# Attention and expert layer: the Reciprocal two steps later, all gathers behind the barrier, turned rows in two buffers

## What was changed

The inversion of an odd group's second half moves from step 5 to step 7 of the next group, its store from 6 to 8, its spreading from 8 to 9, its use from 10 to the last, 11. Tile 0 is gathered behind the barrier with the others; the wait for the stored rows goes to SyncE, ahead of the barrier. `XNT` gets two buffers, taken in turn, and its reuse waits for the products of two tiles before. At the start TensorE does the first half of up(0), turn_x(1), then the second half.

```diff
@@ -742,6 +740,8 @@
                 sp.dma_start(W1s[:, :, e * F:(e + 1) * F], w1_v[e]).then_inc(w1_in, 16)
             for e in range(SOON + 2, E - 1):
                 load_w2(sp, W2s, w2_v, w2_in, e)
+            for k in range(RX):
+                sp.wait_ge(x1_out[k], 16 * (NQD // RX))
 
         MADE = 15
 
@@ -912,7 +912,7 @@
             dve.wait_ge(sl_ready, 1)
             then(dve.tensor_scalar(tok, slp[:, 0:NS], -1.0, float(NTOK), ALU.mult, ALU.add))
             dve.scalar_tensor_tensor(out=IDX[:, :], in0=slp[:, NS:2 * NS], scalar=-float(P), in1=tok,
-                                     op0=ALU.mult, op1=ALU.add).then_inc(idx_ready, 1)
+                                     op0=ALU.mult, op1=ALU.add)
 
         block = ctx.enter_context(nc.Block())
 
@@ -1179,7 +1179,7 @@
                             .then_inc(wp_step, 1)
                     if s == C0 + 6 and n % 2:
                         inverse(n, 0)
-                    if s == 5 and n and n % 2 == 0:
+                    if s == 7 and n and n % 2 == 0:
                         inverse(n - 1, 1)
             route_vector(dve, 0, 1)
             inverse(NB - 1, 1)
@@ -1253,15 +1253,11 @@
                             third(b + 1, name, R1[0:rows_of(name), :])
                     if s == 1 and n and n % 2 == 0:
                         normalise(n - 1, 0)
-                    if s == 10 and n and n % 2 == 0:
+                    if s == LAST and n and n % 2 == 0:
                         normalise(n - 1, 1)
             normalise(NB - 1, 0)
             route_masks(pool)
             normalise(NB - 1, 1)
-            for k in range(RX):
-                pool.wait_ge(x1_out[k], 16 * (NQD // RX))
-            pool.wait_ge(idx_ready, 1)
-            gather_first(pool, Y, x1_rows, IDX, first_x, 0)
 
         @block.sync
         def _(sp):
@@ -1355,9 +1351,9 @@
                         store_den(n, 0)
                     if n % 2 and s == C0 + 8:
                         spread_den(n, 0)
-                    if n and n % 2 == 0 and s == 6:
+                    if n and n % 2 == 0 and s == 8:
                         store_den(n - 1, 1)
-                    if n and n % 2 == 0 and s == 8:
+                    if n and n % 2 == 0 and s == 9:
                         spread_den(n - 1, 1)
             send_out(NB - 1, 1)
             sp.wait_ge(st_ready, NU * NB)
@@ -1381,7 +1377,7 @@
         XG = sb("XG", [P, D])
         X1, XF = Y[:, 0:RING * D], Y[:, RING * D:2 * RING * D]
         XN = sb("XNf", [P, D])
-        XNT = sb("XNT", [P, DC, P])
+        XNT = sb("XNT", [P, 2 * DC * P])
         WS = LT[:, 0:DC * F].rearrange("p (c f) -> p c f", c=DC)
         HT = [LT[:, DC * F + k * F:DC * F + (k + 1) * F].rearrange("p (f t) -> p f t", f=FC) for k in range(2)]
         z0 = sb("z0", [P, D])
@@ -1481,7 +1477,7 @@
                                         bounds_check=NTOK - 1, oob_is_err=False).then_inc(scattered, 16)
 
 
-            for t in range(1, RING):
+            for t in range(RING):
                 gather_first(pool, Y, x1_rows, IDX, first_x, t)
             pool.memset(XG[:, :], 0.0).then_inc(zeroed, 1)
             pool.wait_ge(zeroed, 1)
@@ -1508,16 +1504,16 @@
                     last = pe.transpose(xp[:, c * P:(c + 1) * P], XN[:, c * P:(c + 1) * P], ident[:, :])
                 last.then_inc(xt_ready, 1)
 
-            def up(t, k):
+            def up(t, k, halves=range(FH)):
 
                 pe.wait_ge(xnt_ready, DC * (t + 1))
-                for i in range(FH):
+                for i in halves:
                     pe.wait_ge(ws_ready, FH * t + i + 1)
 
                     for f in range(FC // FH):
                         at = (i * (FC // FH) + f) * P
                         for c in range(DC):
-                            mm = pe.matmul(hp[k][i][:, f, :], WS[:, c, at:at + P], XNT[:, c, :],
+                            mm = pe.matmul(hp[k][i][:, f, :], WS[:, c, at:at + P], XNT[:, (k * DC + c) * P:(k * DC + c + 1) * P],
                                            start=c == 0, stop=c == DC - 1)
                     mm.then_inc(h_ready, 1)
 
@@ -1538,8 +1534,9 @@
                 down(t, k, e)
 
             turn_x(0)
-            up(0, 0)
+            up(0, 0, (0,))
             turn_x(1)
+            up(0, 0, (1,))
             pe.wait_ge(w2_in, 16 * E)
             steps(pe, step, 1, NS - 2)
 
@@ -1591,9 +1588,9 @@
             def affine(t, e):
 
                 dve.wait_ge(xt_ready, t + 1)
-                past(dve, h_ready, FH * t)
+                past(dve, h_ready, FH * (t - 1))
                 for c in range(DC):
-                    dve.tensor_scalar(XNT[:, c, :], xp[:, c * P:(c + 1) * P], PT[:, c, ds(e, 1)],
+                    dve.tensor_scalar(XNT[:, ds((t % 2) * (DC * P) + c * P, P)], xp[:, c * P:(c + 1) * P], PT[:, c, ds(e, 1)],
                                       PT[:, DC + c, ds(e, 1)], ALU.mult, ALU.add).then_inc(xnt_ready, 1)
 
             def step(t, lo, hi, turn=True):
```

More of the change, by code:

```diff
@@ L212, in build @@
         first_x = [sem(f"first_x{t}") for t in range(8)]
-        idx_ready = sem("idx_ready")
         attention(nc, eps, eps2, spare, xv, Wc_down, Wq_up, Wkv_up, Wc_proj, centroids, ident, identb, Y, W1s, w1_v, w1_in,
                   W2s, w2_v, w2_in, LT, LX, Wpx, xr_in, x1_rows, causal, thirds, lg, G, (ln_g, ln_b, b1),
-                  (below, ones, ints, intp), IDX, EX, PT, first_x, idx_ready)
+                  (below, ones, ints, intp), IDX, EX, PT)
         experts(nc, spare, b2, ident, eps, eps2, Y, W1s, w1_in, W2s, w2_in, x1_rows, LT, IDX, EX, PT, first_x, out)
@@ L237, in attention @@
 def attention(nc, eps, eps2, spare, xv, Wc_down, Wq_up, Wkv_up, Wc_proj, centroids, ident, identb, Y, W1s, w1_v, w1_in,
-              W2s, w2_v, w2_in, LT, LX, Wpx, xr_in, x1_rows, causal, thirds, lg, G, params, masks, IDX, EX, PT, first_x,
-              idx_ready):
+              W2s, w2_v, w2_in, LT, LX, Wpx, xr_in, x1_rows, causal, thirds, lg, G, params, masks, IDX, EX, PT):
     below, ones, ints, intp = masks
```

## What the kernel has to compute

```python
x = x + layernorm(attention(layernorm(x)))      # x: 4 x 1024 x 256, causal, 16 heads of 16, one shared key and value head
x = x + layernorm(moe(layernorm(x)))            # 8 experts, 256 -> 1024 -> 256, top 1

def attention(x):
    latent = x @ Wc_down                        # 256 -> 128
    q, k, v = latent @ Wq_up, *split(latent @ Wkv_up)
    return (softmax(mask(q k^T / 4)) v) @ Wc_proj

def moe(x):                                     # for each token, e = argmax(x @ centroids.T)
    xn = (x - mean(x)) * rsqrt(var(x) + eps) * ln_g[e] + ln_b[e]
    return x + relu(xn @ W1[e] + b1[e]) @ W2[e] + b2[e]
```

## Baseline

| | |
|---|---|
| time, median of 3 runs | 893.13 us (892.67 to 896.02) |
| the profiled execution | 891.93 us, span 890.2 us |
| busy in the span | PE 829.3 us (93%), DVE 638.1 (72%), ACT 551.6 (62%), POOL 288.9 (32%) |
| chain that ended last, by line | PE hp L1520 16%, PE yp L1528 15%, PE xp L1508 1% |
| one tile of the experts in that chain | hp L1520 x32 3.57 us, xp L1508 x2 0.22 us, yp L1528 x16 3.46 us |
| last store of `IDX` (VectorE, L914) | starts at 579.01 us, 0.20 us |
| gathers into Y, `x1_rows` by IDX | 7 in 570 to 592 us, 3.0 us from issue to landing (median) |
| granted TensorE clock | 0.50 from 565 to 593 us, 0.64 from 593 to 596, 1.00 from 596 |

### One profiled run, no edit

The page is one execution under the profiler, slowest core; times in us unless marked ns, Lnnn a source line. Parts: engine busy times, 40 slices in busy tenths (PEclk is TensorE's granted clock), DMA queues, the critical chain, the costliest instruction groups (busy, mean ns, idle before and its releaser), DMA issues. The chain is left out here.

```text
span 890.2 us, 20228 instructions
## 1 busy us (share of the span) xinstructions
PE 829.3 (93%) x5520; PEld 495.5 (56%) x5521; DVE 638.1 (72%) x2133; ACT 551.6 (62%) x1244; POOL 288.9 (32%) x547
## 2 busy tenths in 40 slices
PE   7999999999999999999999999549999999999993
PEld 3533333333433334333333338349999999999993
DVE  7789889898888898879889606835555555555552
ACT  3624767776767777667767776145666666666661
POOL 4502322442244233432233222042433333344211
PEclk8977999999999999999999999669999999999998
DMA  6111233222311111101233227930011100110000
GB/s 202 41 41 61 82 102 111 67 69 86 104 59 47 39 59 53 55 28 51 75 114 105 84 79 245 332 98 19 29 34 33 35 29 26 35 31 20 20 22 1
DMA packets 55764, 62.92 MB, mean 71 GB/s; under 512 B 13166, under 2 KB 47366, under 8 KB 55568
## 3 DMA queue, kind: packets, MB, share of 16 engines
q1 hardware_dynamic: 51952, 53.71, 18.5%
q0 software_dynamic: 3744, 8.40, 3.1%
HBM read 36.12 MB, written 9.57 MB: 51 GB/s over the span
## 5 line engine op out<-in xcount | busy, mean ns | idle before, releaser
L1066 ACT ACTIVATE W2s<-bank 128x512 f32<-128x512 f32 (+1 forms) x512 | 257.2, 572 | 127.5 <-PE bank L978 125.2
L1116 DVE CUSTOM_DVE_ANT_0 room_kv<-bank,causal 128x384 bf16<-128x384 f32 (+3 forms) x512 | 220.9, 486 | 32.3 <-PE bank L947 31.0
L978 PE MATMUL bank<-W2s,room_kv 99*128 99x512 bf16 (+3 forms) x768 | 226.5, 332 | 4.6 <-ACT W1s L1066 2.8
L947 PE MATMUL bank<-room_kv,W2s 96*128 96x512 bf16 (+3 forms) x768 | 223.6, 337 | 7.5 <-DVE R L1088 5.5
L1119 DVE TENSOR_REDUCE MP<-bank 128x1 f32<-128x512 f32 x256 | 162.5, 680 | 14.8 <-PE bank L947 14.7
L1248 POOL TENSOR_SCALAR_AFFINE_SELECT W2s<-W2s 128x512 f32<-128x512 f32 x96 | 61.2, 637 | 297.0 <-ACT W2s L1066 294.9
L1520 PE MATMUL hp<-XNT,LT 128*128 128x128 f32 x1248 | 148.4, 278 | 2.5 <-DVE XNT L1596 2.5
L1520 PEld LDWEIGHTS hp<-XNT,LT 128*128 128x128 f32 x1248 | 147.8, 195 | 5.1 <-DVE XNT L1596 3.1
L978 PEld LDWEIGHTS bank<-W2s,room_kv 99*128 99x128 bf16 x768 | 68.3, 98 | 145.2 <-ACT W2s L1066 63.8
L1528 PE MATMUL yp<-W2s,LT 128*128 x624 | 141.2, 379 | 0.7 <-DVE z L1608 0.7
L995 PE MATMUL bank<-W2s,room_kv 128*32 128x512 f32 (+2 forms) x1152 | 129.0, 532 | 0.2 <-ACT W1s L1052 0.2
(11 more groups left out here) (185 smaller groups left out, 774.3 us busy)
## 6 DMA issues: line engine op xcount, KB each, us to landing
W2s<-W2s SPq DMA_DIRECT2D x160, 64.0 KB, 2.6
W1s<-in_L_ffn_W_dram SPq DMA_DIRECT2D x8, 1024.0 KB, 5.5
W2s<-in_L_ffn_W_dram SPq DMA_DIRECT2D x8, 1024.0 KB, 7.5
Y<-in_L_attn_x_dram SPq DMA_DIRECT2D x8, 512.0 KB, 7.4
Y<-W1s SPq DMA_DIRECT2D x32, 128.0 KB
W1s<-den_rows SPq DMA_DIRECT2D x16, 256.0 KB
LT<-in_L_attn_x_dram SPq DMA_DIRECT2D x8, 512.0 KB, 6.6
x_rows<-LT SPq DMA_DIRECT2D x8, 512.0 KB, 4.1
```

Of the source, the lines that this page charges most:

```text
L947: last = pe.matmul(bank[:, at:at + w], Q[0:NR, g, i // BW, h, i % BW * P:(i % BW + 1) * P], K[b % 2][0:NR, k * NQ:k * NQ + w], start=True, ...
L978: last = pe.matmul(dst[:, i, :], K[b % 2][0:KR, j * P:(j + 1) * P], Q[0:KR, g, c, h, off:NQ], start=True, stop=True)
L1066: act.activation(PR[t % RB][:, heads[0]:heads[-1] + 1, off:NQ], unit_of(ST[(NU * n + u) % STB], s), ACT.Exp, scale=SCALE).then_inc(exp_don ...
L1116: op = dve.tensor_tensor_reduce(junk[:, done % 2, at:at + w], src, causal[:, NQ - w:NQ], 1.0, LOWEST, ALU.add, ALU.max, dst)
```

## Expected

TensorE was taken to set most of the time, working without a gap while the experts run, 7.25 us a tile, untouched by the change. 893.1 - 0.2 - 1.0 - 0.4 = 891.5 us, range 889.6 to 894.0 us.

## Timing with the edit

The kernel now needs 1.1% less time.

| | before | after |
|---|---|---|
| time, median of 5 runs each | 892.67 us (891.52 to 896.02) | 883.75 us (882.45 to 885.88) |
| ratio after to before | | 0.9892 (95% interval 0.9868 to 0.9917), that is 9.6 us faster (7.4 to 11.8) |
| span of the profiled execution | 890.2 us | 880.9 us |
| VectorE, first Reciprocal of the denominators (group 1) | 128.56 us | 127.69 us |
| last store of `IDX` (VectorE) | 579.01 us | 572.55 us |

The last line is read from the chain of waits; it was measured the same way in every kernel. The differences of the last five lines, from the first Reciprocal on, are 0.87, 6.46, 8.55, 8.52 and 9.40 us; the spans differ by 9.3. So 5.6 us come from groups 2 to 13 of the attention, 2.1 us between the index list and the first rows, 0.9 us between the first product with W1 and the first with W2.

A forecast was written before the change was run, and what follows sets the result against it.

The forecast's parts named there:

- the moved Reciprocal: Attention: VectorE waited 3.0 us in 4 places for the denominators; two steps later they should be there; counted -0.4 us.
- the discount: Attention: of VectorE's 3.0 us of waits only 0.4 us was counted, since VectorE is not the only limit there.
- The hand-over: Index list to first tile: barrier exit near 581.2 us, normalised rows at 586.9 instead of 587.10 us; -0.2 us.
- My strongest way to a slower kernel: At the barrier: exit stays at 583.56 us, rows come 2.1 us late, nothing from the Reciprocal; 894.2 us.
- The fill: Start of the experts: TensorE's standstill from 596.39 to 597.35 us, waiting for turned rows, goes; -1.0 us, kept to the end.

## Afterwards

### Why the prediction was wrong

The forecast was 891.5 us, 1.6 us faster than before, in a range from 889.6 to 894.0. Measured were 883.75 us, 9.6 us faster by the ratio, or 1.1%, and to more than half a per cent I had given a chance of 0.04. The direction was right, the size was not.

**The main cause is the moved Reciprocal, and it was the most undersized term.** I gave it 0.4 us of the 3.0 us that VectorE had waited for the denominators in attention, since "VectorE is not the only limit there". With the Reciprocal's move alone the kernel took 885.61 us beside 891.15 before: 5.3 us faster (3.8 to 6.8). Four traces with the move have the same lengths for groups 2 to 13, 341.3 to 341.4 us; those of the three kernels that kept the Reciprocal at its old place in all groups have 347.0, 346.5 and 345.3. The step that failed is the discount. The engines' shares (from 60 to 545 us TensorE was busy for 468 of 485 us, VectorE for 403) are averages of the stretch; at this place of each group VectorE is what frees the PSUM banks for TensorE, and TensorE's next product starts when the bank is free. So VectorE's wait was paid about in full: 0.62 us of wait gave 0.85 us of time, 0.99 gave 1.21, 0.30 gave 0.24.

In the two profiled executions these groups differ by 5.6 us. Of these, 3.0 us are the waits, about 1.6 us are a fall of TensorE's clock in group 10, and about 1.0 us is what I had put at nothing, the place of the Reciprocal itself: its 0.35 us on VectorE stood where TensorE waits for a bank. Even the groups that never waited became 0.15 to 0.2 us shorter, and TensorE's gap in them fell from 0.66 and 0.61 us to 0.46 and 0.45.

**A part that I did not consider is the clock.** In group 10 a wait of 1.07 us stood where the move saved 2.92 us. Behind it TensorE stood idle for 0.40 and 1.18 us, was busy for 3.43 of the 5 us up to the end of that gap, and its granted clock then fell from 1.00 to 0.50 for 3.4 us, which is about 1.6 us of time. The fall came at that place in two of three executions with the Reciprocal at its old place there (3.43 and 3.53 us busy of 5), not in the third (wait of 0.76 us, 3.74 busy), and in none of five with the Reciprocal moved there (4.5 busy in each). With the move made in group 10 alone the kernel took 888.94 us, 1.8 us faster (0.2 to 3.4). But the idling does not decide alone. With gaps of 0.31 and 1.18 us and 3.51 of 5 us busy, the clock stayed up in group 4 of the kernel before and in group 2 of the kernel with the gather's move alone. And where the whole change lacked only the gather's move, it fell at 517 us, in group 15, behind 5 us in which TensorE was busy for 3.85 us, as it was at that place in the seven other executions, which kept their clock. That VectorE's wait brings the fall is thus suggested by these eight executions and not shown; what decides it stays open.

The Trainium skill, page "TensorE: Matmul & The Clock Gate", section "A second HAM failure mode: psum-queue depth-cycling", describes a kernel whose TensorE idles briefly and often between groups of products, while it cycles through PSUM banks, and loses clock by that. The trace of the kernel before agrees in that no gap before its fall in group 10 was longer than 1.18 us; it shows one fall there, not a repeated one.

**The hand-over, from the index list through the barrier to the first tile, was sized at 0.2 us and gave 2.1.** From the start of the list's store to the first normalised rows it took 8.09 us before and 6.00 after, 5.98 with the gather's move alone and 6.00 with the whole change less the buffers, against 8.00 to 8.10 in the four other kernels that kept the gather in front. The error was to read 2.0 us, from the end of GpSimd's issue to the exit, as the barrier's own price, and to keep it. They were the rest of GpSimd's drain, which lasted 3.4 us, until the gather had landed; a barrier with no gather in flight let the engines go about 0.2 us after VectorE's last instruction. So the gather started as early behind the barrier as ahead of it (1.31 and 1.22 us after the start of the index list's store), and ScalarE's two copies, which had held up the first rows, ran during its transfer. That these copies were a hold-up, and about 1.6 us from statistics to rows without them (1.51 measured), was right. My strongest way to a slower kernel, an exit that the gather doesn't set, did not occur.

**The fill was right in mechanism and about right in size.** The forecast was 1.0 us from the two buffers, the gap in which TensorE waited for the second tile's turned rows. It closed. What can be read of it in one execution depends on when TensorE's clock rises from 0.50 to 1.00, which differs between executions. From the first product with W1 to the first with W2, by the clock's rise counted from the start of that stretch (us):

| | rise, then time to the first product with W2 |
|---|---|
| one buffer | 3.51: 10.74; 4.02: 10.99; 5.10: 11.51; 5.36: 11.63; 5.93: 11.91 |
| two buffers | 4.18: 9.84; 5.83: 10.61; 6.10: 10.75 |

The one-buffer points lie on a line of 0.48 us per us of rise; those with two lie 1.2 us under it each time. In the profiled execution of the whole change the rise came at 6.10 instead of 5.36, which took 0.4 of it, leaving 0.9. The 1.2 us are the gap itself, 0.96 us, and a slow restart behind it: the second tile's 32 products with W1 took 3.84 us there and take 3.57 in the loop. The forecast had counted the gap alone.

**The sum.** Timed alone, neither the gather (890.16 us, 2.1 us faster to 1.2 slower) nor the buffers (892.18 us, 1.5 faster to 3.3 slower) could be told from the scatter of the runs, which is 888.1 to 895.7 us for the kernel before. Taken back from the whole change, they leave 885.23 us without the buffers and 884.71 without the gather, 7.7 and 8.4 us faster than before. Both agree with parts that add: 5.3 + 2.1 + 1.2 = 8.6 us, inside the 7.4 to 11.8 of the whole. The traces are sharper. From the index list to the end of the span, at an equal rise of the clock, an estimate gives 311.2 us in the three kernels with neither part, 309.2 in the two with the gather moved, 309.9 in the two with two buffers and 308.0 with both: 2.0 and 1.3 us, kept to the end. The 0.87 us by which the two profiled executions differ ahead of the first Reciprocal are no part of the change: the clock was low for 6.8 us at the start of the one and 3.4 of the other, and this stretch varied in the other traces too. The range was too narrow: its lower end, 3.5 us under the time before, left no room for the 3.0 us of waits to be paid in full beside the other terms, let alone increased.

### What to carry to other kernels

An engine's wait in a tightly coupled pipeline is not to be discounted by shares of busy time: look at the instructions just behind the wait, and see whether the other engine's next start is released by them. Price the instruction itself too, where it stands between another engine and its next start: here 0.15 to 0.2 us for a Reciprocal of 0.35 us. Where waits of TensorE bunch up, leave room in the range for a fall of its clock, about 1.6 us each here, which comes in some executions and not in others. And before a block ends, ask which transfers an engine's drain will wait for: a transfer started early ahead of a barrier can hold everybody until it lands, and started right behind it may land as soon.

### What the runs showed of the hardware

- GpSimd's drain at the end of a block with an indirect gather outstanding took 3.33 to 3.42 us (five traces), near the gather's 3.1 us to landing; the three traces without one in flight show no such drain, and the barrier cost about 0.2 us.
- TensorE's granted clock fell to 0.50 for 3.4 us after gaps of no more than 1.18 us, and stayed at 1.00 after almost the same gaps elsewhere. A fall of 6.8 us came in the whole change less the gather's move, at 517 us, after gaps of no more than 0.59 us that all eight traces have; there the stretches around it took 2.7 us longer than in the whole change (48.88 and 57.25 for 47.64 and 55.79 us).
- With the waits gone, two groups of attention repeated within 0.03 us in four kernels and four executions. With them, the same two groups varied by up to 0.6 us with VectorE's wait for one small transfer, and by about 1.6 us more with the clock.
